# Joint stage of a gated cross-attention kernel: the eight maxima of the older batch move from the head to the foot of VectorE's step

## The chip, the cores and the metric

The kernel runs on one core of one Trainium2 chip. The metric is the device time of one execution in microseconds (us). The kernel before was timed three times; the median is 1334.62 us. One further execution was profiled, and all rows below come from that one.

## What is computed

The input is a batch of 16 sequences of 256 tokens with 512 features. The reference applies four residual blocks; cut to what matters here:

```
x = x + tanh(g_xattn[0]) * L0_attention(layernorm(x), ctx, ctx)      # 16 heads, strided mask
x = x + tanh(g_ffn[0])   * L0_ffn(layernorm(x))                      # routed feed-forward, result scattered back
x = x + tanh(g_xattn[1]) * L1_attention(layernorm(x), ctx, ctx, mask) # one head, softmax(x ctx^T) ctx
x = x + tanh(g_ffn[1])   * L1_ffn(layernorm(x))                      # int8-like quantised feed-forward
```

The last block scales its normalised input by a quantile of its absolute values: `amax = max(quantile(abs(h), 0.995), 1e-5)`. The kernel finds that quantile from candidates: of every 128 values in a row it keeps the eight largest magnitudes.

## The kernel before

The kernel runs stage after stage. The stage that is changed, the "joint stage" (function phase2b3), does three things for each of the 16 batches: it scatters the routed feed-forward's rows back and adds them to the residual; it runs the second attention; and it forms the normalised input `hid` of the last block and picks the candidates for the quantile. After it come the quantile search and the two products of the last block, which can't begin before the last candidates are there.

A batch has two tiles of 128 tokens. The stage is a software pipeline: in step i (STEPS is 21) each engine runs an order written out by hand, in which different parts belong to different batches. Each engine has its own queue, and works strictly in that order; engines wait for each other through counting semaphores. The names used below:

- TensorE, step i: attend(i-3, 0), turn_ctx(i-1, 0), turn_perm(i), turn_ctx(i-1, 1), attend(i-3, 1), turn_xn(i-1, 0), scatter(i, 0), turn_xn(i-1, 1), scores(i-1, 0), scatter(i, 1), turn_e(i-2), scores(i-1, 1). attend (L1350) multiplies the turned exponentials with the context, and waits for `e_out`. scatter (L1307) fills the banks that VectorE's add reads. turn_e (L1342) turns the exponentials. turn_perm is L1297.
- ScalarE, step i: hidden(i-4) twice (L1424), ctx_out(i-1) twice, centred(i-1, 0), permT_out(i), centred(i-1, 1), xn_out(i-1) twice, exps(i-2) (L1411), magnitudes(i-4) (L1430), e_turned(i-2) (L1418, which sets `e_out`), and in the last eight steps estimate (L1439 to L1443).
- GpSimd, step i: rstd1(i-2), spreads(i+2) (which waits for a turn_perm), gains(i-4) (two passes over 1024 columns, L1512 and L1514, that read and write SBUF and end in `hid`), rstd2(i-3).
- VectorE, step i: maxima(i-5) (eight MAX8, L1590), variance1(i-1) (L1543, L1546, L1556), logits(i-2) (L1577), attended(i-3, 0) (L1602), softmax(i-2) (L1582 and L1584), attended(i-3, 1), scale_mask(i-1) (L1567), add(i, 0) (L1539), variance2(i-3), inverse(i-2) (L1595, L1597), add(i, 1).
- SyncE's queue issues all loads and the stores of the stage. Neither maxima nor magnitudes issues a transfer.

There is one buffer `ha` for the magnitudes. ScalarE's magnitudes(b) writes it and VectorE's maxima(b) reads it. So that it isn't overwritten too early, magnitudes waits for the maxima of the batch before:

```
def magnitudes(b):
    act.wait_ge(s["hid_done"], b + 1)
    if b >= 1:
        act.wait_ge(s["max_done"], b)
    act.activation(ha[:, :, :], hid[:, b * NT:(b + 1) * NT, :], ACT.Abs).then_inc(s["abs_done"], 1)
```

In step i that is magnitudes(i-4), waiting for maxima(i-5).

Of the kernel before, what the change touches and what calls it, by code (L numbers as in the profile page):

```python
# [1172 lines left out]
def phase2b3(nc, inter_d, perm, gmask, gf, x_mid, ctx, mask, gx, ln_g, ln_b, K, x3_d, hid, cand, minus_t, stage, stage_out):  # L1173
# [6 lines left out]
    with ExitStack() as es:  # L1180
# [41 lines left out]
        live = lambda b: 0 <= b < B  # L1222
# [309 lines left out]
        def _(dve):  # L1532
# [3 lines left out]
            def add(b, t):  # L1536
                dve.wait_ge(s[f"scattered{t}"], b + 1)
                dve.wait_ge(s[f"x_in{b % XD}"], 16 * (b // XD + 1))
                dve.scalar_tensor_tensor(xy[b % XD][:, t, :], bo[t][:, :], tgf[:, :], xy[b % XD][:, t, :], ALU.mult, ALU.add).then_inc(s[f"added{t}"], 1)  # L1539
# [9 lines left out]
            def variance1(b):  # L1549
                wait_all(dve, "added", b + 1)  # L1550
                if b >= 2:
                    dve.wait_ge(s["rstd1"], b - 1)
                    wait_all(dve, "norm", b - 1)
                moments(xy[b % XD], st, mv[b % 2]).then_inc(own, 1)
                dve.wait_ge(own, n.next(own))
                dve.tensor_scalar(nm[b % 2][:, :], mv[b % 2][:, :, 0], -1.0, None, ALU.mult).then_inc(s["mean1"], 1)  # L1556

            def variance2(b):
                wait_all(dve, "x3_done", b + 1)
                if b >= 2:  # L1560
                    dve.wait_ge(s["rstd2"], b - 1)
                moments(xy[b % XD], st2, mv2[b % 2]).then_inc(s["var2"], 1)

            def scale_mask(b):

                dve.wait_ge(s[f"m_in{b % 2}"], 16 * (b // 2 + 1))
                dve.tensor_scalar(mks[b % 2][:, :, :], mk[b % 2][:, :, :].rearrange("p t k -> p (t k)").rearrange("p (k t) -> p t k", t=NT),  # L1567
                                  -1000000000.0, None, ALU.mult).then_inc(s["mask_done"], 1)

            def logits(b):  # L1570
                dve.wait_ge(s["rstd1"], b + 1)
                dve.wait_ge(s["mask_done"], b + 1)
                wait_all(dve, "S_full", b + 1)
                if b >= 2:
                    dve.wait_ge(s["e_full"], b - 1)
                for t in range(NT):
                    dve.scalar_tensor_tensor(e[b % 2][:, t, :], bS[:, t * S:(t + 1) * S], rs[b % 2][:, t:t + 1],  # L1577
                                             mks[b % 2][:, :, :].rearrange("p t k -> p (t k)"), ALU.mult, ALU.add).then_inc(s["S_taken"], 1)

            def softmax(b):  # L1580
                dve.wait_ge(s["S_taken"], NT * (b + 1))
                dve.tensor_reduce(mx[b % 2][:, :], e[b % 2][:, :, :], AX.X, ALU.max).then_inc(own, 1)  # L1582
                dve.wait_ge(own, n.next(own))
                dve.tensor_scalar(mx[b % 2][:, :], mx[b % 2][:, :], -1.0, None, ALU.mult).then_inc(s["soft"], 1)  # L1584

            def maxima(b):
                dve.wait_ge(s["abs_done"], b + 1)
                for k in range(NT * C):
                    c = (b * NT * C + k) * 8
                    a = dve.max(cand[:, c:c + 8], ha[:, k // C, (k % C) * SEG:(k % C + 1) * SEG])  # L1590
                a.then_inc(s["max_done"], 1)

            def inverse(b):
                dve.wait_ge(s["exp"], b + 1)
                dve.reciprocal(z[b % 2][:, :], z[b % 2][:, :]).then_inc(own, 1)  # L1595
                dve.wait_ge(own, n.next(own))
                dve.tensor_scalar(rz[b % 2][:, :], z[b % 2][:, :], tgx[:, :], None, ALU.mult).then_inc(s["rz_done"], 1)  # L1597

            def attended(b, t):
                dve.wait_ge(s["rz_done"], b + 1)  # L1600
                dve.wait_ge(s[f"O_full{t}"], b + 1)
                dve.scalar_tensor_tensor(xy[b % XD][:, t, :], bO[t][:, :], rz[b % 2][:, t:t + 1], xy[b % XD][:, t, :], ALU.mult, ALU.add).then_inc(s[f"x3_done{t}"], 1)  # L1602
# [7 lines left out]
            dve.wait_ge(s["identb_done"], 1)  # L1610
            dve.wait_ge(s["tanh_done"], 2)
            for i in range(STEPS):
                if live(i - 5):
                    maxima(i - 5)
                if live(i - 1):
                    variance1(i - 1)
                if live(i - 2):
                    logits(i - 2)
                if live(i - 3):
                    attended(i - 3, 0)  # L1620
                if live(i - 2):
                    softmax(i - 2)
                if live(i - 3):
                    attended(i - 3, 1)
                if live(i - 1):
                    scale_mask(i - 1)
                if live(i):
                    add(i, 0)
                if live(i - 3):
                    variance2(i - 3)  # L1630
                if live(i - 2):
                    inverse(i - 2)
                if live(i):
                    add(i, 1)


DF = 2048
# [983 lines left out]
```

## Time and profile before

| what | value |
|---|---|
| median of three runs | 1334.62 us (1332.08 to 1337.98) |
| profiled execution, its own time | 1331.91 us |
| its span, first to last instruction | 1329.9 us |
| mean granted TensorE clock | 0.942 of full speed |
| busy: TensorE matmul, VectorE, ScalarE, GpSimd | 88%, 68%, 50%, 40% of the span |
| joint stage, from its first TensorE work to its last VectorE work | about 804.8 to 1025.9 us |

Times in rows are microseconds from the start of the span. The span leaves out about 2 us of the execution's own time. Shares over the whole span mix stages with different limits, so the rows below are all of the joint stage, but for two of an earlier idle stretch of TensorE. The stage's step is counted from the start of attend(·, 0) on TensorE.

### The profile page before, as it was taken

Reading aid. Unit: us, or ns where it says so; the run is one execution under the profiler, and the core shown is the slowest. Engines: PE = TensorE matmul, PEld = TensorE weight load, DVE = VectorE, ACT = ScalarE, POOL = GpSimd, SP = SyncE. Lnnn points to the kernel's source line nnn. Section 1 sums busy time; section 2 is a strip of 40 time slices with the busy share of each in tenths; the row PEclk is TensorE's granted clock in tenths of the full one; section 3 lists DMA queues with packets and bytes.
Section 4 is the critical chain, followed back from the end, with each engine's and each line's share of the span. In section 5 each row is a group of like instructions: output and inputs, shape, how many; then the busy total and the mean of one; then the engine's idle time right before and its main releaser. Section 6 shows DMA issues by size and latency. Waiting matters only on the chain. (4 is left out here: it accounts for less than half of the span.)

```text
span 1329.9 us, 25019 instructions
## 1 busy us (share of the span) xinstructions
PE 1175.4 (88%) x9011; PEld 868.6 (65%) x9022; DVE 906.6 (68%) x2156; ACT 660.2 (50%) x1116; POOL 525.7 (40%) x448
## 2 busy tenths in 40 slices
PE   5899999999999997589999975999993299946998
PEld 4788888888888886377666632656661288843443
DVE  4677677667776776354554432799994799886874
ACT  3344444444444443223344342566774289758992
POOL 1233333333333333238776761366665000002452
PEclk9899999999999999799999996999996599977999
DMA  6222223322333213495788799999940689845994
GB/s 234 68 86 97 96 97 110 104 95 97 109 101 115 101 65 128 158 339 198 276 307 296 299 347 331 395 314 345 323 171 34 150 207 368 355 192 208 418 363 150
DMA packets 127599, 274.14 MB, mean 206 GB/s; under 512 B 44272, under 2 KB 55312, under 8 KB 120848
## 3 DMA queue, kind: packets, MB, share of 16 engines
q1 hardware_dynamic: 113840, 235.04, 49.8%
q0 software_dynamic: 10688, 36.71, 7.7%
q10 hardware_dynamic: 2976, 1.14, 0.3%
q8 instruction: 57, 0.93, 0.3%
q14 instruction: 38, 0.31, 0.1%
HBM read 155.16 MB, written 109.31 MB: 199 GB/s over the span
## 5 line engine op out<-in xcount | busy, mean ns | idle before, releaser
L1976 PE MATMUL p_z<-qT,w1T 128*128 128x256 bf16 (+1 forms) x1152 | 114.4, 263 | 10.1 <-DMA qT<-ring 10.0
L1976 PEld LDWEIGHTS p_z<-qT,w1T 128*128 128x128 bf16 x1152 | 102.7, 99 | 21.5 <-DMA qT<-ring 10.1
L2442 POOL DMA_DIRECT2D ring<-residual x32 | 28.4, 888 | 217.3 <-POOLq L111 186.5
L390 PE MATMUL p_M<-p_ctxTh,early 128*128 128x256 f32 x512 | 100.3, 290 | 1.9 <-DVE early L723 1.9
L1145 DVE COPY p_selT<-p_sel 128x512 f32<-128x512 f32 x64 | 44.3, 692 | 82.9 <-PE p_sel L999 82.9
L390 PE MATMUL p_M<-p_xnTh,early 128*128 128x256 f32 x512 | 99.0, 287 | 1.1 <-DVE p_V L796 1.1
L2463 PE MATMUL p_o<-w2T,p_Gq 128*128 128x512 bf16 x376 | 85.1, 384 | 6.3 <-DVE p_Gq L2510 6.0
L390 PEld LDWEIGHTS p_M<-p_ctxTh,early 128*128 128x128 f32 x512 | 82.2, 192 | 2.3 <-issue 2.3
L390 PEld LDWEIGHTS p_M<-p_xnTh,early 128*128 128x128 f32 x512 | 80.6, 188 | 4.1 <-issue 4.1
L647 POOL TENSOR_TENSOR p_rs<-p_ve,p_mhalf 128x2 f32<-128x2 f32 x32 | 22.4, 699 | 151.5 <-DVE p_ve L713 151.4
L390 PE MATMUL p_M<-early,p_ctxTh 128*128 128x512 f32 x256 | 81.4, 399 | 0.6 <-ACT p_kT L560 0.6
L657 POOL TENSOR_TENSOR p_xb<-ring,p_tgbo 128x1024 f32<-128x1024 f32 x16 | 39.2, 2450 | 93.4 <-DVE p_sharedk L847 75.4
L390 PE MATMUL p_M<-p_ctxTl,early 128*128 128x256 f32 x256 | 72.6, 284 | 0.0
L2463 PEld LDWEIGHTS p_o<-w2T,p_Gq 128*128 128x128 bf16 x384 | 37.9, 99 | 52.0 <-DVE p_Gq L2510 5.7
L390 PE MATMUL p_M<-p_xnTl,early 128*128 128x256 f32 x256 | 71.8, 281 | 0.0
L1089 ACT ACTIVATE p_selT<-p_sel 128x512 f32<-128x512 f32 x64 | 38.2, 597 | 67.0 <-PE p_sel L999 67.0
L560 ACT ACTIVATE p_qT<-p_M,p_bqT 128x256 f32<-128x256 f32 x64 | 26.9, 471 | 84.0 <-PE p_M L390 84.0
L2162 DVE MAX8 cand<-hid 128x8 f32<-128x128 f32 x320 | 62.4, 322 | 3.4 <-ACT hid L2121 3.4
L1350 PE MATMUL p_O<-p_cin,p_eT 128*128 128x512 f32 x128 | 62.2, 613 | 2.2 <-ACT p_eT L1418 2.2
L1041 PE MATMUL p_lay<-p_f,p_inner 64*128 64x512 f32 x208 | 58.6, 639 | 3.4 <-DVE ring L1137 2.6
L1073 ACT ACTIVATE ring<-p_lay 128x512 f32<-128x512 f32 x52 | 31.1, 597 | 61.3 <-PE p_lay L1041 58.1
L1332 PE MATMUL p_S<-p_ctxT,p_xnT 128*128 128x256 f32 x256 | 61.0, 381 | 0.2 <-ACT p_xnT L1404 0.2
(373 smaller groups left out, 3231.6 us busy)
## 6 DMA issues: line engine op xcount, KB each, us to landing
inter_d<-ring SPq DMA_DIRECT2D x64, 512.0 KB, 4.8
p_rows<-inter_d SPq DMA_DIRECT2D x32, 1024.0 KB, 9.4
activations<-hid SPq DMA_DIRECT2D x20, 1024.0 KB, 6.9
xparts<-p_parts SPq DMA_DIRECT2D x16, 768.0 KB, 3.3
activations<-third SPq DMA_DIRECT2D x12, 1024.0 KB, 6.7
hid<-activations SPq DMA_DIRECT2D x12, 1024.0 KB, 15.1
ring<-in_x_dram SPq DMA_DIRECT2D x16, 512.0 KB, 4.2
ring<-in_ctx_dram SPq DMA_DIRECT2D x16, 512.0 KB, 5.0
```

What stands on the lines that cost most here:

```text
L390: mm = pe.matmul(out, left[a][:, c, lcols], right[e][:, c, rcols], start=(k == 0), stop=(k == len(terms) - 1))
L657: pool.tensor_tensor(xb[par][:, :, :], xin[par][:, :, :], tgbo[:, :].rearrange("p (a d) -> p a d", a=1).broadcast_to([P, NT, D]), ALU.add) ...
L1041: mm = pe.matmul(bank(n, a)[:, :], inner[rows, j, h * P:(h + 1) * P], f2s[2 * j // PAIRS][rows, j % (PAIRS // 2), :], start=True, stop=True)
L1073: act.activation(stage[n % RING][:, 0, :], bank(n, 0)[:, :], ACT.Copy).then_inc(s["lay_act"], 1)
L1089: act.activation(*picked(q, u), ACT.Copy).then_inc(s["sel_act"], 1)
L1145: dve.tensor_copy(*picked(q, u)).then_inc(s["sel_dve"], 1)
L1332: mm = pe.matmul(bS[:, t * S:(t + 1) * S], xnT[:, c, t * P:(t + 1) * P], ctxT[b % 2][:, c, :], start=(c == 0), stop=(c == C - 1))
L1350: mm = pe.matmul(bO[t][:, :], eT[:, k, t, :], cin[b % CD][:, k, :], start=(k == 0), stop=(k == NT - 1))
L1976: mm = pe.matmul(bank, w1T[:, c, fc * P:(fc + 1) * P], qT[:, bass.ds(first, tiles), c, :], start=(c == 0), stop=(c == C - 1))
L2162: a = dve.max(cand[:, c:c + 8], Gs[j % R][:, t, :, k * OCT:(k + 1) * OCT])
L2442: pool.dma_start(y[n % YR][:, :], x3_d[:, token_tile(n), :]).then_inc(s[f"x_in{n % YR}"], 16)
L2463: mm = pe.matmul(bo[n % len(bo)][:, :], Gq[n % QR][:, k, :], w2T[:, k, :], start=(k == 0), stop=(k == FC - 1))
```

## The change

VectorE's call of maxima(i-5) is moved from the head of step i to its foot, behind add(i, 1). No instruction is added or taken away, and no wait is edited. The first call is still in step 5, the last still in step 20.

```diff
             for i in range(STEPS):
-                if live(i - 5):
-                    maxima(i - 5)
                 if live(i - 1):
                     variance1(i - 1)
...
                 if live(i):
                     add(i, 1)
+                if live(i - 5):
+                    maxima(i - 5)
```

## Rows read from the trace of the kernel before

**Rows 1.** Busy time in stretches of one step: start:end, length, engines, PEclk, DMA share, GB/s.
```profile
906.91:918.40 11.49, 11.49 (x63) 6.92 (x62) 11.32 (x30) 7.88 (x15) 7.92 (x12) 1.00 0.96 321
...
964.35:976.86 12.51, 11.71 (x64) 6.84 (x62) 12.25 (x36) 9.18 (x20) 8.28 (x13) 1.00 0.96 359
```

**Rows 2.** Timeline of TensorE: start, length, line, operation, count.
```profile
849.48 1.88 PE L1350 MATMUL p_O<-p_cin,p_eT 128*128 128x512 f32 x4
...
905.18 1.89 PE L1332 MATMUL p_S<-p_ctxT,p_xnT 128*128 128x256 f32 x8
906.91 1.88 PE L1350 MATMUL p_O<-p_cin,p_eT 128*128 128x512 f32 x4
...
909.07 0.27 PE L1297 MATMUL p_E<-p_identb,p_spread 128*128 128x128 bf16 x2
...
915.18 1.07 PE L1307 MATMUL p_s<-p_rows,p_permT 128*32 128x512 f32 x8
...
969.74 0.66 PE L1312 MATMUL p_T<-p_ident,p_xn 128*128 128x128 f32 x4 [0.80 <-ACT p_xn L1392]
```

**Rows 3.** Line 1430 (magnitudes): its instructions and what its idle time ended on.
```profile
L1430 ACT ACTIVATE p_ha<-hid x16: 1046/1048/1057, 857.6 to 1023.1; 128x1024 f32<-128x1024 f32 x16
its engine sat idle before it (us, times) until:
  POOL hid L1514: 11.2, 3
```

**Rows 4.** Timeline of ScalarE: magnitudes and e_turned, one step and the tail.
```profile
905.38 0.60 ACT L1418 ACTIVATE p_eT<-p_E 128x512 f32<-128x512 f32 x1 [0.78 <-PE p_E L1342]
...
1004.92 1.06 ACT L1430 ACTIVATE p_ha<-hid 128x1024 f32<-128x1024 f32 x1 [1.31 <-POOL hid L1514]
1005.88 0.58 ACT L1418 ACTIVATE p_eT<-p_E 128x512 f32<-128x512 f32 x1
```

**Rows 5.** Timeline of VectorE: step 4, which has no maxima at its head.
```profile
852.13 0.68 DVE L1582 TENSOR_REDUCE p_mx<-p_e 128x2 f32<-128x512 f32 x1
852.85 2.25 DVE L1584 TENSOR_SCALAR p_mx<-p_mx 128x2 f32<-128x2 f32 x1
855.01 0.74 DVE L1602 SCALAR_TENSOR_TENSOR p_xy<-p_O,p_rz,p_xy 128x512 f32<-128x512 f32 x1
855.67 2.01 DVE L1567 TENSOR_SCALAR p_masks<-p_mask 128x256 f32<-128x256 f32 x1
...
860.03 0.74 DVE L1539 SCALAR_TENSOR_TENSOR p_xy<-p_s,p_tgf,p_xy 128x512 f32<-128x512 f32 x1
860.69 1.64 DVE L1590 MAX8 cand<-p_ha 128x8 f32<-128x128 f32 x8
```

**Rows 6.** Timeline of GpSimd: the two passes of gains in step 4.
```profile
852.72 2.36 POOL L1512 TENSOR_TENSOR p_hh<-p_hh,p_lng 128x1024 f32<-128x1024 f32 x1
855.15 2.36 POOL L1514 TENSOR_TENSOR hid<-p_hh,p_lnb 128x1024 f32<-128x1024 f32 x1
```

**Rows 7.** Timeline of VectorE: scale_mask outside gains, and the turn of a steady step.
```profile
843.36 0.28 DVE L1567 TENSOR_SCALAR p_masks<-p_mask 128x256 f32<-128x256 f32 x1
...
917.47 0.74 DVE L1539 SCALAR_TENSOR_TENSOR p_xy<-p_s,p_tgf,p_xy 128x512 f32<-128x512 f32 x1
918.12 1.63 DVE L1590 MAX8 cand<-p_ha 128x8 f32<-128x128 f32 x8
```

**Rows 8.** Stretches of half a us around an idle TensorE, columns as in rows 1.
```profile
39.50:40.00 0.50, 0.01 (x1) 0.00 (x0) 0.39 (x1) 0.37 (x2) 0.50 (x1) 1.00 0.67 250
41.50:42.00 0.50, 0.00 (x0) 0.00 (x0) 0.50 (x1) 0.00 (x0) 0.50 (x1) 0.70 1.06 410
```

**Rows 9.** Timeline of TensorE: attend at the full and, for most of it, at the half clock.
```profile
997.94 3.60 PE L1350 MATMUL p_O<-p_cin,p_eT 128*128 128x512 f32 x8
...
1006.51 5.95 PE L1350 MATMUL p_O<-p_cin,p_eT 128*128 128x512 f32 x8 [2.20 <-ACT p_eT L1418]
```

## The prediction

> **What bounds the kernel now.** I read the busy times of the profile's page first: no engine is busy for the whole span, so the stage of the change has to be looked at by itself. Its stretches, cut at the start of attend(·, 0) on TensorE (call that moment a), show a step of 11.49 us in which TensorE is busy for 11.49 us at the full clock; VectorE has 11.32 us busy and the transfers are under way nearly all the time [rows 1]. So TensorE sets the step, and anything that makes it wait once per step costs its whole length.
>
> Then I asked what magnitudes waits for, because the edit touches the two ends of its buffer. Line 1430 has sixteen instructions and only three idle times before them, all ended by GpSimd's `hid`, none by MAX8 [rows 3]. The wait for the older maxima is met long before it is asked for.
>
> Last I read the timelines. TensorE ends scores(·, 1) and goes straight into attend(·, 0): 905.18 + 1.89 = 907.07, and attend starts at 906.91, overlapped as pipelined work is [rows 2]. e_turned ends at 905.38 + 0.60 = 905.98 [rows 4]. So `e_out` comes only 0.93 us before TensorE needs it. That is all the slack on this edge.
>
> **The change, part by part.** *VectorE's own work* keeps its amount: the eight MAX8 take 1.63 us either way [rows 7]. From step 5 on, even the order of kinds is the same, since the foot of one step adjoins the head of the next. What changes is which batch they serve: between add(i, 1) and variance1(i) VectorE did maxima(i-4), and will do maxima(i-5). Nothing is issued to a transfer queue, none is moved past one. I put VectorE's work itself at 0.
>
> *The wait for `abs_done`*, VectorE's side, becomes easier by a whole step. It was not waited for in steady steps, so it gains 0.
>
> *The wait for `max_done`*, ScalarE's side, is where the price lies. magnitudes(i-4) of step i needs maxima(i-5), which now ends step i on VectorE, behind add(i, 1). Behind magnitudes in ScalarE's queue stand e_turned(i-2), estimate, hidden and ctx_out. For e_turned waits attend(i-2, 0), the first work of TensorE's next step. So each step now has a ring in which nothing overlaps: attend, then the work up to scatter(i, 1), add, maxima, magnitudes, e_turned, next attend.
>
> How long is the ring? Step 4 of the kernel before is a sample of it, because VectorE had no maxima at its head there. It starts at a = 849.48 [rows 2]. softmax's last instruction (L1584), asked for at 852.85, takes 2.25 us and ends at 855.10, just after GpSimd's first pass of gains (852.72 + 2.36 = 855.08). scale_mask (L1567), asked for at 855.67, takes 2.01 us and ends at 857.68, just after the second pass (857.51) [rows 5, 6]; away from gains it takes 0.28 us [rows 7]. These two are held back until a pass ends. So add(·, 1) starts only at 860.03, and the MAX8 behind it end at 860.69 + 1.64 = 862.33, which is a + 12.85 [rows 5]. From there: a handover of 0.05, magnitudes to the start of e_turned 1005.88 - 1004.92 = 0.96, e_turned 0.58 [rows 4], and a handover 1006.51 - 1006.46 = 0.05 to attend [rows 4, 9] (I take the same 0.05 for VectorE to ScalarE). The ring is 12.85 + 0.05 + 0.96 + 0.58 + 0.05 = 14.49 us against 11.49: **+3.00 us a step**.
>
> The lower bound of the ring leaves out the stalls on GpSimd: scatter(·, 1) ends at 915.18 + 1.07, which is 9.34 after its a of 906.91 [rows 2]; add to maxima 0.65, maxima 1.63 [rows 7], then the same 1.64. That is 13.26, +1.77 a step. It can't be less as long as TensorE's order stands. I take 14.49, because a sample with the same queues showed it.
>
> *Which steps pay.* magnitudes(1) in step 5 is the first that waits, magnitudes(15) in step 19 the last. Steps 5 to 15 have a scatter: 11 of them, 33.0 us. One of these, that from 964.35 to 976.86, already lost 1.0 us before [rows 1], partly in a wait of TensorE [rows 2], and that loss is covered: 32.0. Steps 16 to 18 have no scatter, but maxima still stand at VectorE's foot behind inverse. There magnitudes already waits for `hid` in three places, 11.2 us in all [rows 3]; the bounds are 0 (hidden under that wait) and 3.0 each. I take 2.7, 8 in all, since with the passes of gains in the same place VectorE reaches its foot about as late as in step 4. Step 19 hides it: 0. Together **+40 us**.
>
> *The clock.* TensorE now idles 3.0 us in each step. In an earlier stretch it went idle at 39.5 after steady work, and the granted clock fell from full to half between 41.5 and 42.0 [rows 8], 2.0 to 2.5 us into the idleness. After such a fall eight matmuls of attend took 5.95 us instead of 3.60 [rows 9]. What stands before the end of turn_perm, 2.43 us in a step (909.34 - 906.91) [rows 2], then takes up to 2.43 x 0.65 = 1.6 us longer, and through spreads and gains this delays VectorE's foot. Bounds: 0 and 1.6 us a step, 0 and 18 us in all. One idle time of 2 to 2.5 us that brought a fall, against one of 3.0 us here, which doesn't stand at the same place in each step, lets me take half: **+9 us**.
>
> On this the Trainium skill has a rule that speaks against the change: "TensorE: Matmul & The Clock Gate", section "HAM oscillation", says that a loop which leaves TensorE idle in each iteration can be put back to the slow clock in each. Rows 8 agree that a short idleness is enough; no row shows a loop of this kind. By that rule of the Trainium skill the term would be 18 us.
>
> The sum: 1331.9 + 40 + 9 = 1381. The profiled execution was 2.7 us faster than the median of the runs, so the median I forecast is **1383 us**, +3.6%.
>
> **Rivals.**
> *The clock stays up.* An idle time of 3.0 us with full work on both sides might not bring it down. 1331.9 + 40 + 2.7 = 1375. For it: no steady step of this stage shows a fall; against it: rows 8.
>
> *The clock falls in every step.* 1331.9 + 40 + 18 + 2.7 = 1393. It is decided by how the idle time lies from step to step. It is the case that the Trainium skill's rule above would give.
>
> *The short ring.* If scale_mask is asked for before the first pass of gains ends, it gets out at that end and not at the end of the second, and VectorE is at add(·, 1) before scatter is done. 11 x 1.77 - 1 + 3 x 1.8 = 24: 1358. Decided at a + 5.7, where the second pass starts (855.15 in step 4); scale_mask was asked for at a + 6.2 there. Half a us of phase would do it, but softmax's last instruction is itself held until a + 5.6 [rows 5, 6].
>
> *No cost.* As VectorE's sequence of kinds is unchanged, the change could do nothing but relabel, and with variance1 earlier in step 5 give back the 1.0 us lost later: 1331.9 - 1.0 + 2.7 = 1334, not slower. It is decided at attend: maxima would have to end by 11.49 - 1.64 = a + 9.85. Against it: scatter(·, 1) alone ends at a + 9.34, and add and maxima need 2.28 more.
>
> **How the numbers follow.** Chances: forecast 0.52, clock up 0.18, clock down in every step 0.14, short ring 0.11, no cost or something unthought of on that side 0.05. The forecast's own range is 1378 to 1390. The range given reaches from 1362, which leaves out most of the short ring, to 1398, which takes in the fall in each step with some us for the tail. A measurement of this kernel can tell about 0.5% (7 us) from no change. Slower by more than that: all but the last case, 0.95; the last splits into 0.03 within and 0.02 faster.
>
> **What would show it.** Right: magnitudes (L1430) shows idle times ended by DVE L1590, some fourteen of them; e_turned no longer waits for turn_e; attend(·, 0) waits about 3.0 us for ScalarE's e_turned in each of some ten steps; the step from attend to attend is 14 to 16 us; L1584 and L1567 take about 2 us each; the granted clock dips to half in some of these steps. The stages after are as long as before. Wrong: a step of 13.3 us would mean the short ring; steps of 14.5 with the clock at full throughout would take out the 9 us; a step of 11.5 and no wait on MAX8 would overturn the reading of the queue. What could make the sum too small is a second delay per step that no sample shows, for instance ctx_out or hidden coming late behind the blocked queue, so that TensorE waits for a second time.

## The result, and the profile after

The changed kernel takes 1380.22 us (median of four runs, 1378.56 to 1381.08) against 1333.35 us before: the ratio is 1.0348, with a 95% interval of 1.0331 to 1.0366. The forecast was 1383 us, and slower.

The span of the profiled execution went from 1329.9 to 1379.1 us, 49.2 us more. Cut at the starts of attend(·, 0), the difference lies in these places. Step 5 starts at 864.76 instead of 860.97; nothing has changed up to there, so these 3.8 us are a difference between two executions (in the nine profiles of this case that start lies anywhere from 860.97 to 865.58). From step 5 to step 16 it is 163.27 us (864.76 to 1028.03) instead of 127.38 (860.97 to 988.35): +35.9. From step 16 to the first instruction of the next stage it is 50.09 us (to 1078.12) instead of 41.02 (to 1029.37): +9.1. All that comes after differs by less than half a us. So in the joint stage itself the change costs 45.0 us in these two profiles.

This is what magnitudes waits for, in the view of its line, which in the kernel before named GpSimd alone [rows 3]:

```profile
L1430 ACT ACTIVATE p_ha<-hid x16: 1047/1057/1057, 861.4 to 1071.9; 128x1024 f32<-128x1024 f32 x16
its engine sat idle before it (us, times) until:
  DVE cand L1590: 62.9, 14
  POOL hid L1514: 4.9, 1
```

Fourteen of the sixteen now wait for the eight MAX8, 62.9 us in all. The timeline of ScalarE and that of TensorE show the order of release in one step (start, length, line, and in brackets the idle time before and who ended it):

```profile
923.85 1.06 ACT L1430 ACTIVATE p_ha<-hid 128x1024 f32<-128x1024 f32 x1 [4.73 <-DVE cand L1590]
924.81 0.58 ACT L1418 ACTIVATE p_eT<-p_E 128x512 f32<-128x512 f32 x1
```
```profile
910.80 1.98 PE L1350 MATMUL p_O<-p_cin,p_eT 128*128 128x512 f32 x4 [1.74 <-ACT p_eT L1418]
...
925.45 1.98 PE L1350 MATMUL p_O<-p_cin,p_eT 128*128 128x512 f32 x4 [2.90 <-ACT p_eT L1418]
```

magnitudes stands idle for 4.73 us until the maxima end; e_turned follows with no wait of its own, where it waited for turn_e before [rows 4]; and attend, which went on without a gap before [rows 2], waits 2.90 us for e_turned. The steps, as stretches of busy time (columns as in rows 1, the granted clock is the number ahead of the transfers' share):

```profile
879.29:895.63 16.34, 13.45 (x63) 7.39 (x63) 13.36 (x28) 7.77 (x16) 7.89 (x11) 0.90 0.83 295
895.63:910.80 15.17, 13.43 (x63) 7.86 (x63) 9.77 (x28) 7.81 (x16) 8.04 (x11) 0.89 0.66 201
910.80:925.45 14.65, 11.76 (x63) 6.84 (x63) 13.24 (x28) 7.77 (x16) 7.89 (x11) 1.00 0.91 325
925.45:940.08 14.63, 11.75 (x62) 6.83 (x62) 13.24 (x28) 7.76 (x16) 7.89 (x11) 1.00 0.76 265
...
999.72:1013.86 14.14, 11.75 (x62) 6.83 (x62) 12.74 (x28) 8.86 (x20) 7.18 (x9) 1.00 0.64 239
...
1040.87:1053.56 12.69, 7.27 (x12) 2.94 (x12) 6.03 (x20) 5.33 (x13) 6.02 (x6) 0.63 0.10 41
```

A step at the full clock is 14.63 to 14.65 us, against 11.49 [rows 1], and 14.14 and 14.17 in steps 14 and 15, the first in which spreads has no more batch. In step 17, the last row, the mean clock is 0.63. In four of the ten steps from step 6 to step 15 the mean clock is about 0.9; those took 16.34, 15.17, 15.18 and 15.18 us.

### The profile page after: what moved, and what is told of

Its sections match the earlier page's. It is cut to its first block and busy times, and to the rows that moved or that the text cites. A ratio compares the mean times of both kernels' runs of the same rounds, so it can differ in the third digit from the quotient of the medians.

```text
span 1379.1 us, 25019 instructions
## 1 busy us (share of the span) xinstructions
PE 1192.7 (86%) x9011; PEld 875.0 (63%) x9022; DVE 917.6 (67%) x2156; ACT 658.4 (48%) x1116; POOL 524.7 (38%) x448
## 5 line engine op out<-in xcount | busy, mean ns | idle before, releaser
L1350 PE MATMUL p_O<-p_cin,p_eT 128*128 128x512 f32 x128 | 70.2, 679 | 35.8 <-ACT p_eT L1418 35.8
L1350 PEld LDWEIGHTS p_O<-p_cin,p_eT 128*128 128x128 f32 x128 | 24.6, 210 | 60.7 <-ACT p_eT L1418 40.8
```

Source lines behind the costliest of these rows:

```text
L1350: mm = pe.matmul(bO[t][:, :], eT[:, k, t, :], cin[b % CD][:, k, :], start=(k == 0), stop=(k == NT - 1))
```

## The experiments

Every kernel below starts from the changed one, in which the maxima stand last. The ratios are to the kernel before, run on the same chip.

**A second buffer of magnitudes.** A store buffer of the stage before, idle here, serves as the second one, so magnitudes waits, once, for those stores.

```diff
-        hh, ha = sbt("hh", [P, NT, D]), sbt("ha", [P, NT, D])
+        hh, ha = sbt("hh", [P, NT, D]), [sbt("ha", [P, NT, D]), stage[1]]
...
-                if b >= 1:
-                    act.wait_ge(s["max_done"], b)
-                act.activation(ha[:, :, :], ...
+                if b == 1:
+                    for done in stage_out:
+                        act.wait_ge(done, 16 * (NSB * PAIRS * 2 // len(stage_out)))
+                if b >= 2:
+                    act.wait_ge(s["max_done"], b - 1)
+                act.activation(ha[b % 2][:, :, :], ...
...
-                    a = dve.max(cand[:, c:c + 8], ha[:, k // C, ...
+                    a = dve.max(cand[:, c:c + 8], ha[b % 2][:, k // C, ...
```

> Maxima stay last in VectorE's step; magnitudes gets a second buffer, so in step i it waits for the maxima of two batches before, which end about 1.4 us into the step. Theory (the price is the wait of magnitudes for the older maxima, with e_turned queued behind it): the price goes, 1331 to 1338 us, no idle time of magnitudes ended by MAX8, step 11.5 us. Rival (the price comes from VectorE's own new order, whatever the buffer): about 1380 us still.

Measured: 1334.11 us, ratio 1.0008 (0.9996 to 1.0021). The view of magnitudes' line (it is L1433 here) and TensorE's timeline:

```profile
  POOL hid L1517: 11.2, 3
```
```profile
888.55 1.88 PE L1350 MATMUL p_O<-p_cin,p_eT 128*128 128x512 f32 x4
...
900.04 1.88 PE L1350 MATMUL p_O<-p_cin,p_eT 128*128 128x512 f32 x4
```

The only idle times of magnitudes are again the three ended by `hid`, 11.2 us as before [rows 3], and the step is 11.49 us (900.04 - 888.55). VectorE's order is that of the changed kernel. So VectorE's order in itself costs nothing that can be measured; the wait on the one buffer is the price.

**e_turned ahead of magnitudes.** The wait stays; what stands behind it is changed.

```diff
-                if live(i - 4):
-                    magnitudes(i - 4)
                 if live(i - 2):
                     e_turned(i - 2)
+                if live(i - 4):
+                    magnitudes(i - 4)
```

> Maxima stay last and there is one buffer, but ScalarE does e_turned before magnitudes, so that TensorE's next attend no longer stands behind the blocked one. Theory (what costs is what is queued behind the wait, e_turned above all): most of the price goes. What is left is a ring through hidden and gains: 0.05 + 0.96 + 1.42 + 4.9 + 0.1 + 0.66 + 1.47 + 0.3 + 0.65 + 1.64 = 12.2 us a step against 11.5, so 1338 to 1350 us; magnitudes still waits for MAX8. Rival (ScalarE's blocked time itself is the price, whoever is behind): 1370 to 1380 us.

Measured: 1348.36 us, ratio 1.0110 (1.0085 to 1.0135). Two views, of magnitudes' line and of TensorE's timeline:

```profile
  DVE cand L1590: 26.0, 13
```
```profile
899.67 1.88 PE L1350 MATMUL p_O<-p_cin,p_eT 128*128 128x512 f32 x4
...
911.98 1.88 PE L1350 MATMUL p_O<-p_cin,p_eT 128*128 128x512 f32 x4
...
917.18 0.66 PE L1312 MATMUL p_T<-p_ident,p_xn 128*128 128x128 f32 x4 [0.60 <-ACT p_xn L1392]
```

magnitudes still waits thirteen times for the maxima, but attend doesn't wait in these steps; the step is 12.31 us in six of the eleven steps from 5 to 15 (12.2 was worked out), and TensorE waits later in it, at turn_xn, for centred, which stands behind hidden in ScalarE's queue. One step, in which the clock fell, took 15.23 us (973.54 to 988.77). About two thirds of the price were e_turned's place in the queue. A third is left: the ring through hidden and what follows it, and that one step.

**Maxima in the middle**, one buffer.

```diff
                     attended(i - 3, 1)
+                if live(i - 5):
+                    maxima(i - 5)
                 if live(i - 1):
                     scale_mask(i - 1)
...
-                if live(i - 5):
-                    maxima(i - 5)
```

> Maxima stand between attended(i-3, 1) and scale_mask(i-1), in VectorE's time held back by GpSimd's second pass, and end about 7.8 us into the step; magnitudes asks for them at 8.1. Theory (a threshold: nothing is paid while they end before magnitudes and e_turned need them, about 8 to 9.9 us into the step): 1330 to 1338 us. Rival (each us that the maxima come later is paid): about 1355 to 1365 us.

Measured: 1333.74 us, ratio 1.0009 (0.9994 to 1.0024). VectorE's timeline, in the step whose attend starts at 896.01:

```profile
902.20 1.63 DVE L1590 MAX8 cand<-p_ha 128x8 f32<-128x128 f32 x8
903.75 0.45 DVE L1567 TENSOR_SCALAR p_masks<-p_mask 128x256 f32<-128x256 f32 x1
904.12 0.74 DVE L1539 SCALAR_TENSOR_TENSOR p_xy<-p_s,p_tgf,p_xy 128x512 f32<-128x512 f32 x1
```

The maxima end 7.8 us into the step (902.20 + 1.63 - 896.01) instead of 1.4, and nothing is paid in the steady steps; scale_mask takes 0.45 us here, since the maxima filled the time in which it was held back (2.01 in [rows 5]). So the price is no slope but a threshold, which lies between 7.8 and the 12.85 of the foot. The equal total hides two differences. From step 5 to step 16 the profile has 126.35 us instead of 127.38, since the one step of 12.51 us [rows 1] is gone; from there to the next stage it has 43.31 instead of 41.02, and in these last steps magnitudes waits for the maxima after all, once:

```profile
  DVE cand L1590: 6.3, 1
```

**scale_mask behind the maxima**, out of the way of gains.

```diff
-                if live(i - 1):
-                    scale_mask(i - 1)
...
                 if live(i - 5):
                     maxima(i - 5)
+                if live(i - 1):
+                    scale_mask(i - 1)
```

> Maxima last with one buffer as in the change, and scale_mask(i-1) moved behind them, out of GpSimd's second pass. Theory (the ring of 14.5 us has 1.2 us in it from scale_mask held back by GpSimd; without it scatter(i, 1) sets VectorE's foot): step 13.3 us, TensorE's idle time 1.7 to 1.8 us, 1356 to 1362 us, granted clock 1.00 in the steps. Rival (scale_mask's 2 us is cover time that doesn't set the ring): 1378 to 1382 us, step 14.6 us.

Measured: 1361.37 us, ratio 1.0207 (1.0180 to 1.0234). A stretch of one step, and VectorE's timeline in the step whose attend starts at 905.61:

```profile
892.11:905.61 13.50, 11.75 (x62) 6.84 (x62) 11.61 (x28) 7.77 (x16) 7.91 (x11) 1.00 0.82 284
```
```profile
909.08 2.26 DVE L1584 TENSOR_SCALAR p_mx<-p_mx 128x2 f32<-128x2 f32 x1
911.25 0.74 DVE L1602 SCALAR_TENSOR_TENSOR p_xy<-p_O,p_rz,p_xy 128x512 f32<-128x512 f32 x1
911.91 0.74 DVE L1539 SCALAR_TENSOR_TENSOR p_xy<-p_s,p_tgf,p_xy 128x512 f32<-128x512 f32 x1
...
915.12 0.75 DVE L1539 SCALAR_TENSOR_TENSOR p_xy<-p_s,p_tgf,p_xy 128x512 f32<-128x512 f32 x1 [0.68 <-PE p_s L1307]
915.79 1.64 DVE L1590 MAX8 cand<-p_ha 128x8 f32<-128x128 f32 x8
917.34 0.27 DVE L1567 TENSOR_SCALAR p_masks<-p_mask 128x256 f32<-128x256 f32 x1
```

scale_mask takes 0.27 us there, and add(·, 1) now waits for scatter, as the lower bound assumed. All eleven steps from 5 to 15 are near 13.5 us: 148.40 us from step 5 to 16 (865.21 to 1013.61). TensorE idles 1.75 us ahead of each attend(·, 0) from step 6 to 16, and the clock is at 1.00 in all ten steps between. The 1.1 us between this ring and the long one (14.64 - 13.50) is what scale_mask, held back by GpSimd, adds to it.

**The changed kernel again, and with TensorE kept busy.** Both were run on the same chip; the second adds work whose result isn't used:

```diff
             for i in range(STEPS):
+                if 6 <= i <= 16:
+                    for _k in range(18):
+                        pe.transpose(bT[0][:, 0:P], ident[:, :], ident[:, :])
                 if live(i - 3):
                     attend(i - 3, 0)
```

> The changed kernel itself, beside which the next one is read: 1378 to 1382 us, steps of 14.6 us, of which three to six with a granted clock below full. No theory says anything else.

> The changed kernel with 18 idle transposes (of the identity, into a bank that is free there, result not used) ahead of attend(i-3, 0) in steps 6 to 16, which fill some 2.6 of TensorE's 2.9 us of waiting. Theory (after a fall of the clock the step is longer, 3.3 us in all in the trace of the change): no fall in steps 6 to 16, every such step 14.6 us or less, 3 to 4 us less than the changed kernel in the same job, 1374 to 1378 us. Rival (the falls cost nothing over the stage, since a late start of gains lets VectorE pass it): same time as the changed kernel within 1 us, steps of 14.6 where there were 15.2.

Measured: the changed kernel 1379.62 us, ratio 1.0349 (1.0333 to 1.0365); kept busy 1375.16 us, ratio 1.0307 (1.0290 to 1.0323). The intervals are apart, so the falls of the clock do cost something, some 4.5 us. TensorE's timeline of the second around one wait, and two of its steps:

```profile
889.32 2.13 PE L1357 MATMUL p_T<-p_ident 128*128 128x128 f32 x18
892.38 1.98 PE L1350 MATMUL p_O<-p_cin,p_eT 128*128 128x512 f32 x4 [0.93 <-ACT p_eT L1421]
```
```profile
877.73:892.38 14.65, 13.72 (x81) 8.87 (x81) 13.24 (x28) 7.76 (x16) 7.89 (x11) 1.00 0.89 341
892.38:907.01 14.63, 13.71 (x80) 8.86 (x80) 13.23 (x28) 7.75 (x16) 7.90 (x11) 1.00 0.73 261
```

From step 5 to 16 it takes 159.96 us (863.20 to 1023.16), with no step above 14.65; the changed kernel took 163.27 in its first profile and 164.46 in this second one (863.30 to 1027.76), in which the clock fell in five of the ten steps and not in four.

**Maxima in the middle and two buffers**, the edits of two kernels above together.

> Maxima between attended(i-3, 1) and scale_mask(i-1), and two buffers of magnitudes. Theory (in the middle the maxima are hidden in VectorE's held time and the one late step of 12.5 us is gone, and with a second buffer the last steps don't wait for them): about 1 us below the kernel before, ratio 0.998 to 1.000. Rival (the place in the step makes no difference beyond the wait): the same time, ratio 0.9995 to 1.0015 as with two buffers and maxima last.

Measured: 1335.31 us, ratio 1.0015 (1.0004 to 1.0027): a miss, at the upper end of the rival's range. The 1.0 us in the steady steps is there, as with the maxima in the middle and one buffer (149.33 us from step 3 to 16, 838.89 to 988.22, against 150.36), but the last steps lose more. In step 18, VectorE's timeline:

```profile
1012.78 0.75 DVE L1605 SCALAR_TENSOR_TENSOR p_xy<-p_O,p_rz,p_xy 128x512 f32<-128x512 f32 x1 [1.60 <-PE p_O L1350]
1013.45 1.64 DVE L1593 MAX8 cand<-ring 128x8 f32<-128x128 f32 x8
1015.00 1.27 DVE L1546 BATCH_NORM_STATS2 p_st<-p_xy 128x6 f32<-128x512 f32 x2
```

The maxima of an older batch stand ahead of the last variance2, whose chain through hidden and gains ends the stage: hidden of the last batch starts 11.70 us after its attend (1018.24 - 1006.54), against 10.16 before (1016.67 - 1006.51). These two differences leave +0.5 us; the rest of the 2.2 us between the medians isn't placed. No kernel tried here beats the kernel before.

## Why the prediction was right, point by point

*The wait.* It was read out of the queue: magnitudes(i-4) waits for maxima(i-5), e_turned stands behind it, attend behind that. The fourteen idle times, the wait of attend for e_turned, and the kernel with two buffers, at the time of the kernel before with the same VectorE order, show it.

*The ring.* From step 4 of the kernel before a ring of 14.49 us was worked out; most steps at the full clock took 14.63 to 14.65. The chain at the foot is the predicted one. The two instructions held back by gains are there too, in VectorE's timeline of the change:

```profile
914.27 2.26 DVE L1584 TENSOR_SCALAR p_mx<-p_mx 128x2 f32<-128x2 f32 x1
...
917.10 2.00 DVE L1567 TENSOR_SCALAR p_masks<-p_mask 128x256 f32<-128x256 f32 x1
...
921.46 0.74 DVE L1539 SCALAR_TENSOR_TENSOR p_xy<-p_s,p_tgf,p_xy 128x512 f32<-128x512 f32 x1
922.12 1.64 DVE L1590 MAX8 cand<-p_ha 128x8 f32<-128x128 f32 x8
```

The eleven steps without falls, read from the kernel kept busy, cost 159.96 - 127.38 = 32.6 us; 32.0 were predicted. The lower bound of the ring, 13.26, is near the 13.50 us of the kernel with scale_mask at the foot.

*The last steps* were put at 8 us and cost 9.1, but that the total comes so near is partly luck. The prediction placed the three waits for `hid` in steps 16 to 18. The trace of the kernel before has none in step 16, one of 1.31 us in step 17 [rows 4], and the two long ones in steps 18 and 19:

```profile
1014.18 1.06 ACT L1430 ACTIVATE p_ha<-hid 128x1024 f32<-128x1024 f32 x1 [4.95 <-POOL hid L1514]
...
1023.13 1.06 ACT L1430 ACTIVATE p_ha<-hid 128x1024 f32<-128x1024 f32 x1 [4.94 <-POOL hid L1514]
```

Instead of 2.7 us each, step 16 cost 3.25 us, step 17 4.12, and all from the start of step 18 to the next stage 1.70. Part of it is the clock, which this term had left out: in step 17 the eight matmuls of attend took 6.63 us, against 3.60 in [rows 9].

*The clock* is the term that was mis-sized: 9 us were taken, half of the bound; 3.3 us (163.27 - 159.96) were paid in the profiled execution, 4.5 in the other. Falls were not much rarer than assumed, four of ten steps in one profile and five in the other. Their price was smaller: in the first profile 1.70 us in one step, near the bound of 1.6, but 0.53 in the other three; in the second between 0.54 and 1.45. The step that said "through spreads and gains this delays VectorE's foot" left out what a late gains gives back. In one of those three steps, the timelines of GpSimd and VectorE in the change show:

```profile
900.34 2.35 POOL L1512 TENSOR_TENSOR p_hh<-p_hh,p_lng 128x1024 f32<-128x1024 f32 x1
```
```profile
899.95 0.17 DVE L1584 TENSOR_SCALAR p_mx<-p_mx 128x2 f32<-128x2 f32 x1
902.10 0.75 DVE L1602 SCALAR_TENSOR_TENSOR p_xy<-p_O,p_rz,p_xy 128x512 f32<-128x512 f32 x1 [1.99 <-PE p_O L1350]
902.77 0.28 DVE L1567 TENSOR_SCALAR p_masks<-p_mask 128x256 f32<-128x256 f32 x1
...
906.81 0.75 DVE L1539 SCALAR_TENSOR_TENSOR p_xy<-p_s,p_tgf,p_xy 128x512 f32<-128x512 f32 x1 [0.72 <-PE p_s L1307]
907.48 1.63 DVE L1590 MAX8 cand<-p_ha 128x8 f32<-128x128 f32 x8
```

With turn_perm late, gains' first pass starts at 900.34, after softmax's last instruction. attended(·, 1) then waits for the late second attend, and scale_mask behind it is asked for only just as the first pass has ended (900.34 + 2.35 = 902.69). So neither is held back. The step is then the short ring with a slow piece in it, and TensorE waits only 1.74 us at its end. So in these three steps the fall of the clock, a term of the sum, brought the short ring, a rival, with it; the prediction had treated them as independent. In the second profile, too, three of the five steps with a fall end in a wait of 1.75 us. The rule of the Trainium skill that was weighed ("TensorE: Matmul & The Clock Gate", section "HAM oscillation") names the kind of loss rightly, and a fall in each step, as in the loop that it describes (with waits of some 3 to 5 us, where this one has 2.9 at most in these steps), is not what happened here: four and five in ten.

The terms added up to 49 us, and the profiled joint stage paid 45.0 (32.6 + 3.3 + 9.1): the clock was put 5.7 us too high, the last steps 1.1 and the steady steps 0.6 too low. That the two spans differ by 49.2 us is chance, since 3.8 of them lie ahead of step 5. The forecast of 1383 (its terms add up to 1383.6) was 2.8 us above the measured median: the clock's term made it too high, the smaller errors gave part of that back, and the kernel before, too, came out 1.3 us lower than the 1334.62 that was known.

The rivals are out as accounts of the changed kernel: the clock didn't stay up, it didn't fall in each step, the short ring came only in some steps with a fall, and the cost was not nothing. The first of them is what the kernel kept busy shows: 1375.16 us, with the clock up in steps 6 to 15, where 1375 had been worked out.

## What to carry to other kernels

Where engines run hand-written orders of a software pipeline, read a moved piece of work together with the buffer that it frees: look up who waits for that buffer, and what stands behind the waiter in its queue. The place on the moving engine may be free, as here with two buffers, and the wait still closes a ring through three engines. A sample of the new ring is often already in the trace, in the filling steps of the pipeline, where the moved piece is missing; such a step gave the ring to within 0.2 us.

## What had not been expected of the hardware

TensorE's clock fell around an idle time of only 1.95 us, in the kernel with e_turned first. Stretches of half a us (columns as in rows 8) show the wait and the fall; TensorE had worked until 978.13, and went on at 980.08:

```profile
979.50:980.00 0.50, 0.00 (x0) 0.00 (x0) 0.50 (x1) 0.50 (x2) 0.50 (x1) 1.00 0.79 307
980.00:980.50 0.50, 0.42 (x3) 0.42 (x4) 0.50 (x1) 0.50 (x3) 0.50 (x1) 0.76 1.02 393
```

If the clock was full up to the fall and half behind it, the mean of 0.76 puts the fall at about 980.25 (an estimate), when TensorE was already at work again. In each of the two profiles of the changed kernel, six idle times of 2.9 us from step 6 to 15 brought a fall four times and none twice; one of 2.4 us brought a fall in the second profile, two such none in the first; and eleven idle times of 1.75 us in the kernel with scale_mask at the foot went by without a slower attend. So the length of the idle time alone didn't decide it in these runs.
